# A recurrence with attention beside it: GpSimd's operations moved behind the state, values turned once per iteration

### What is the reference?

```python
def cell(h, x):
    gi = x @ W_ih + b_ih
    gh = h @ W_hh + b_hh
    r = jax.nn.sigmoid(i_r + h_r)
    z = jax.nn.sigmoid(i_z + h_z)
    n = jnp.tanh(i_n + r * h_n)
    return (1.0 - z) * n + z * h
...
q, k = apply_rope(x @ Wq), apply_rope(x @ Wk)
v = x @ Wv
attn1 = causal_attn(q1, k1, v)
attn2 = causal_attn(q2, k2, v)
attn = rms_norm(attn1 - lam * attn2, ln_w, ln_b) * (1.0 - LAMBDA_INIT)
x = x + attn @ Wo
x = x + ffn(cond2(x))          # 8 experts, one per token, ternary weights
```

### What does the change do?

GpSimd's operations are placed behind the wait for each step's state and spread over other steps. The projections are made in three steps instead of two. The new values of an iteration (32 columns) are turned once by two transposes, copied by ScalarE, and put by one DMA into a tile that stands by position, from which the products with the values read; the transpose of each unit and the once-made tile of old values are gone. The first two units' value products are made in one step, and their selection is one wider VectorE operation. The high-part reset products of the narrow iterations write 64 columns instead of 32.

```diff
--- before.py
+++ after.py
...
-        vT = view(ar_v, 0, [KC, B, T])
-        v0 = sb("v0", [P, B, KC, P])
+        vk = view(ar_v, 0, [2, B, KC, P])
+        vst = sb("vst", [P, KC * P])
...
+            def place_values(i):
+
+                sp.wait_ge(v_cp, i * U)
+                if i > 1:
+                    sp.wait_ge(o_mm, (i - 1) * U)
+                at = (i - 1) * U
+                sp.dma_start(vk[at % P:at % P + U, at // P].rearrange("t b h f -> t (b h f)"),
+                             vst[3 * COLS:P, :]).then_inc(v_in, 16)
+
+            for i in range(1, NBLK + 1):
+                if 2 <= i <= HALF:
+                    next_weights(i - 1)
+                if HALF + 2 <= i <= 3 * E + 1:
+                    next_weights(i - 2)
+                place_values(i)
...
-        L_Q, L_S, L_E, L_T, L_O, L_P = 2, 4, 5, 6, 7, 8
+        L_Q, L_S, L_E, L_T, L_O, L_P = 3, 4, 5, 6, 7, 8
...
             def keep(i, v):
 
-                past(pool, proj_mm, v(0))
-                pool.wait_ge(h_rdy, v(9))
+                pool.wait_ge(h_rdy, v(1))
+                past(pool, proj_mm, v(-8))
                 g.tensor_copy(hist[:].rearrange("p u o c -> p (u o) c"),
                               hp[:].rearrange("p u o c -> p (u o) c")[:, :, 1:3]).then_inc(hist_rdy, U)
 
             tb = lambda ap: ap.rearrange("p (t b) -> p b t", b=B)
 
-            def rope_products(i, v):
-                cs = lambda n: C[n][:, bass.ds(i * U - U, U)].unsqueeze(1).unsqueeze(3).broadcast_to([P, 4, U, B])
-                qk = lambda ap: ap.rearrange("p m (t b) -> p m t b", b=B)
+            cs = lambda i, n: C[n][:, bass.ds(i * U - U, U)].unsqueeze(1).unsqueeze(3).broadcast_to([P, 4, U, B])
+            qk = lambda ap: ap.rearrange("p m (t b) -> p m t b", b=B)
+
+            def rope_cos(i, v):
+                pool.wait_ge(qk_rd, v(0))
+                past(pool, kv_rdy, v(-8))
+                g.tensor_tensor(qk(rp[:, 0]), qk(qkv[:, 0:4, :]), cs(i, "cos"), ALU.mult).then_inc(rope_t, 4)
+
+            def rope_sin(i, v):
                 pool.wait_ge(rot_rdy, v(0))
-                g.tensor_tensor(qk(rp[:, 0]), qk(qkv[:, 0:4, :]), cs("cos"), ALU.mult).then_inc(rope_t, 4)
-                g.tensor_tensor(qk(rp[:, 1]), qk(rot[:]), cs("sin"), ALU.mult).then_inc(rope_t, 4)
-
-            def rope_sums(i, v):
+                g.tensor_tensor(qk(rp[:, 1]), qk(rot[:]), cs(i, "sin"), ALU.mult).then_inc(rope_t, 4)
+
+            def new_queries(v):
                 pool.wait_ge(rope_t, v(0))
+                past(pool, qb_rdy, v(-8))
+                g.tensor_tensor(qT[:].rearrange("p s t b -> p s (t b)"), rp[:, 0, 0:KC], rp[:, 1, 0:KC],
+                                ALU.add).then_inc(qt_rdy, U)
+                pool.wait_ge(qt_rdy, v(0))
+
+            def new_keys(i, v):
                 past(pool, s_mm, v(-8))
-                for s in range(KC):
-                    g.tensor_tensor(kT[:, s, :, bass.ds(i * U - U, U)], tb(rp[:, 0, KC + s]), tb(rp[:, 1, KC + s]),
-                                    ALU.add).then_inc(kv_rdy, 2)
+                bt = lambda ap: ap.rearrange("p s (t b) -> p s b t", b=B)
+                g.tensor_tensor(kT[:, :, :, bass.ds(i * U - U, U)], bt(rp[:, 0, KC:]), bt(rp[:, 1, KC:]),
+                                ALU.add).then_inc(kv_rdy, 4)
                 if not (isinstance(i, int) and i == 1):
-                    g.tensor_copy(maskb[:, bass.ds(i * U - 2 * U, 2 * U)], trib[:]).then_inc(kv_rdy, 2)
+                    g.tensor_copy(maskb[:, bass.ds(i * U - 2 * U, 2 * U)], trib[:]).then_inc(kv_rdy, 4)
                 else:
-                    g.tensor_copy(maskb[:, 0:U], trib[:, U:]).then_inc(kv_rdy, 2)
-                g.tensor_tensor(qT[:].rearrange("p s t b -> p s (t b)"), rp[:, 0, 0:KC], rp[:, 1, 0:KC],
-                                ALU.add).then_inc(kv_rdy, 2)
-                pool.wait_ge(kv_rdy, v(0))
-
-            def values(i, v):
-                past(pool, at_mm, v(-8))
-                for s in range(KC):
-                    g.tensor_copy(vT[:, s, :, bass.ds(i * U - U, U)], tb(qkv[:, 4 + s, :])).then_inc(v_rdy, 4)
-
-            def queries(v, s, n, recurrence):
+                    g.tensor_copy(maskb[:, 0:U], trib[:, U:]).then_inc(kv_rdy, 4)
+
+            def queries(v, s, n):
                 b, h = at_unit(n)
                 past(pool, s_mm, v(s - L_Q - 11))
-                if recurrence:
-                    pool.wait_ge(h_rdy, v(s + 1))
                 g.tensor_tensor(qb[:, n % 4], qT[:, h, :, b].unsqueeze(1).broadcast_to([P, SM, U]),
                                 C["qmask"].unsqueeze(2).broadcast_to([P, SM, U]), ALU.mult).then_inc(qb_rdy, 1)
 
@@ -511,26 +528,26 @@
                 if isinstance(i, int) and i == 1:
                     pool.wait_ge(g_p3, 12)
                 for s in range(U):
+                    if recurrence:
+                        pool.wait_ge(h_rdy, v(s + 1))
                     un = unit(s, L_Q, L, Lp)
-                    if un and s < L_Q:
-                        queries(v, s, un[0], recurrence)
+                    if s == 0 and L:
+                        keep(i, v)
+                    if s == 3 and L:
+                        rope_sin(i, v)
+                        new_queries(v)
+                    if s == 4 and L:
+                        new_keys(i, v)
+                    if un:
+                        queries(v, s, un[0])
                     if s == 2 and L:
-                        rope_products(i, v)
-                    if s == 3 and L:
-                        rope_sums(i, v)
-                        queries(v, 2, 0, recurrence)
-                    if un and s > L_Q:
-                        queries(v, s, un[0], recurrence)
-                    if s == 3 and recurrence:
-                        refill(i, v, 0, ga_used, ga_rdy)
-                    if s == 5 and L:
-                        values(i, v)
-                if recurrence:
-                    refill(i, v, 1, gb_used, gb_rdy)
-                if Lp:
-                    gather(i, v)
-                if recurrence:
-                    keep(i, v)
+                        rope_cos(i, v)
+                    if s == 1 and recurrence and not (isinstance(i, int) and i == 0):
+                        refill(i - 1, v, 1, 0, gb_used, gb_rdy)
+                    if s == 5 and recurrence:
+                        refill(i, v, 0, U, ga_used, ga_rdy)
+                    if s == 7 and Lp:
+                        gather(i, v)
 
             schedule(pool, iteration)
...
-                p, w = n % 2, 64 * (L // P) + P
+                p, w = n % 2, 64 * (L // P)
...
-                    if L == T and Lp == P and 3 <= s < 3 + B:
-                        act.wait_ge(v0_mm, s - 2)
-                        a.copy(v0[:, s - 3], bP[:, 0:D].rearrange("p (h d) -> p h d", h=KC)).then_inc(v0_cp, 1)
+                    if s == 3 and L:
+                        act.wait_ge(v_tr, v(0))
+                        if not (isinstance(i, int) and i == 1):
+                            act.wait_ge(v_in, i * 16 - 16)
+                        a.copy(vst[3 * COLS:P, :], bP[3 * COLS:P, 256:512]).then_inc(v_cp, U)
...
-
-            def add_values(v):
-
                 dve.wait_ge(qk_rd, v(0))
-                past(dve, v_rdy, v(-8))
-                nc.vector.tensor_reduce(qkv[:, 4:6], parts[:, 4:6], AX_X, ALU.add).then_inc(proj_rd, U)
                 nc.vector.stream_shuffle(rot[:].rearrange("p m c -> p (m c)"),
                                          qkv[:, 0:4, :].rearrange("p m c -> p (m c)"), swap).then_inc(rot_rdy, U)
+
+            def add_values(v):
+
+                dve.wait_ge(pv_mm, v(0))
+                past(dve, v_tr, v(-8))
+                nc.vector.tensor_reduce(qkv[:, 4:6], parts[:, 4:6], AX_X, ALU.add).then_inc(proj_rd, U)
...
             def own_products(v, s, n, L):
 
+                x = KC if n == 1 else 1
                 dve.wait_ge(o_mm, v(s - L_P - 7))
-                TT(om[:, n % 2], bO[:, 0:64].rearrange("p (h q) -> p h q", h=8),
-                   C["hmask"].unsqueeze(2).broadcast_to([P, 8, U]), ALU.mult).then_inc(o_rd, 1)
+                TT(om[:, n % 2, 0:x].rearrange("p x h q -> p (x h) q"),
+                   bO[:, 0:x * 64].rearrange("p (h q) -> p h q", q=U),
+                   C["hmask"][:, 0:x * 8].unsqueeze(2).broadcast_to([P, x * 8, U]), ALU.mult).then_inc(o_rd, x)
 
             def own_sums(v, s, n, L):
                 b, h = at_unit(n)
                 dve.wait_ge(o_rd, v(s - L_P - 7))
-                if n == 0:
+                if n == 1:
                     past(dve, aa_rdy, v(-16))
-                nc.vector.tensor_reduce(AT[:, h].rearrange("p (q b) -> p q b", b=B)[:, :, b],
-                                        om[:, n % 2].rearrange("p h q -> p q h"), AX_X, ALU.add).then_inc(att_done, 1)
+                for x in range(0 if n == 1 else h, h + 1):
+                    nc.vector.tensor_reduce(AT[:, x].rearrange("p (q b) -> p q b", b=B)[:, :, b],
```

(110 more changed lines are left out.)

### What did one profiled run look like?

How to read it: one execution, slowest core, us unless ns; L and a number is a source line. 1 busy time by engine, 2 the same in 40 slices (tenths; PEclk the granted TensorE clock), 3 DMA queues, 4 the chain that set the end, 5 groups by cost and what they waited for, 6 DMA issues and landing times.

```text
span 840.4 us, 38036 instructions
## 1 busy us (share of the span) xinstructions
PE 741.0 (88%) x12926; PEld 647.6 (77%) x12926; DVE 687.3 (82%) x3700; ACT 473.3 (56%) x1792; POOL 278.3 (33%) x692
## 2 busy tenths in 40 slices
PE   4466899999999999999999999999999998737985
PEld 2134899998899999998999999999999986515343
DVE  3845788888888888888988888888999977647695
ACT  2544366666666666666666666666565555115311
POOL 2330333334333333344333333333333341012440
PEclk9877599999999999999999999999999998655899
DMA  7100000000000000000000000000000000000000
GB/s 254 28 1 2 3 15 12 12 12 12 12 25 12 12 12 12 12 12 15 3 16 23 12 12 12 12 12 0 3 0 0 0 0 2 0 0 1 1 19 32
DMA packets 13185, 13.54 MB, mean 16 GB/s; under 512 B 2300, under 2 KB 12376, under 8 KB 13144
## 3 DMA queue, kind: packets, MB, share of 16 engines
q1 hardware_dynamic: 13144, 13.01, 5.0%
HBM read 11.96 MB, written 1.05 MB: 15 GB/s over the span
## 4 chain that ended last, share of the span: by engine, by line
PE 62%; DVE 21%; ACT 7%; issue 5%; POOL 2%; SPq 1%; DMA 1%; DVEq 0%; POOLq 0%; ACTq 0%
PE bank_A L1326 8%; PE bank_M L1313 6%; PE bank_S L1313 5%; PE bank_Z L1257 4%; PE bank_R L1275 4%; PE bank_O L1338 4%; PE bank_N L1285 4%; PE bank_P L1299 4%; PE bank_R L1257 3%; PE bank_A L1329 3%; PE bank_O L1337 2%; PE bank_R L1224 2%; DVE hp L860 2%; DVE nsum L860 2%; DVE ar_x L1008 2%
## 5 line engine op out<-in xcount | busy, mean ns | idle before, releaser
L500 POOL TENSOR_TENSOR qb<-qT,cf 128x128 f32<-128x128 f32 x256 | 120.0, 475 | 123.2 <-DVE hp L891 90.7
L1326 PE MATMUL bank_A<-Cm,pr 128*128 128x64 f32 x768 | 128.8, 277 | 0.5 <-ACT As L614 0.3
L1326 PEld LDWEIGHTS bank_A<-Cm,pr 128*128 128x128 f32 x768 | 106.8, 193 | 18.0 <-DVE Cm L930 1.2
L614 ACT COPY As<-bank_A 128x192 f32<-128x192 f32 (+1 forms) x256 | 88.1, 344 | 37.5 <-PE bank_A L1329 35.8
L1257 PE MATMUL bank_Z<-hp,whp 128*128 128x32 f16 x2048 | 93.1, 184 | 0.0
L1338 PE MATMUL bank_O<-As 128*128 128x64 f32 x512 | 92.7, 263 | 0.0
L1275 PE MATMUL bank_R<-hp,whp 128*128 128x32 f16 x2192 | 84.5, 182 | 8.5 <-DVE hp L891 6.0
L1285 PE MATMUL bank_N<-hp,whp 128*128 128x16 f16 x2048 | 89.4, 173 | 0.0
L598 ACT ACTIVATE tz<-zsum 128x8 f32<-128x8 f32 x256 | 53.8, 210 | 45.4 <-DVE zsum L860 45.4
L1338 PEld LDWEIGHTS bank_O<-As 128*128 128x128 f32 x512 | 78.9, 194 | 0.4 <-issue 0.2
L1313 PE MATMUL bank_S<-ar_k,qb 128*128 128x128 f32 (+1 forms) x256 | 74.4, 373 | 5.0 <-POOL qb L500 4.9
(11 more groups left out here) (348 smaller groups left out, 2180.6 us busy)
## 6 DMA issues: line engine op xcount, KB each, us to landing
ar_att<-in_L_ffn_wg SPq DMA_DIRECT2D x8, 256.0 KB, 2.6
ar_att<-in_L_ffn_wu SPq DMA_DIRECT2D x8, 256.0 KB, 2.7
ar_att<-in_L_ffn_wd SPq DMA_DIRECT2D x8, 256.0 KB, 2.7
xtb<-in_x SPq DMA_DIRECT2D x4, 256.0 KB, 5.0
out<-ar_v SPq DMA_DIRECT2D x32, 32.0 KB, 1.8
ar_whh<-in_L_cond_W_hh SPq DMA_DIRECT2D x1, 768.0 KB, 4.5
ar_wih<-in_L_cond_W_ih SPq DMA_DIRECT2D x1, 768.0 KB, 6.2
cf<-in_consts SPq DMA_DIRECT2D x1, 571.0 KB, 4.8
```

The source lines that it names most:

```text
L500: g.tensor_tensor(qb[:, n % 4], qT[:, h, :, b].unsqueeze(1).broadcast_to([P, SM, U]), C["qmask"].unsqueeze(2).broadcast_to([P, SM, U]), AL ...
L614: a.copy(As[:, p, 0:w], bA[:, 0:w]).then_inc(at_cp, 1)
L1326: mm(bA[:, c * 64:(c + 1) * 64], pr[:, n % 2, c * P:(c + 1) * P], Cm[:, n % 2], start=True, stop=True)
```

### What were the times without the change?

| | |
|---|---|
| time, median of 3 | 839.07 us |
| profiled execution | 842.43 us, span 840.4 us |
| TensorE busy (matmul) | 741.0 us, 88% |
| VectorE busy | 687.3 us, 82% |
| ScalarE busy | 473.3 us, 56% |
| GpSimd busy | 278.3 us, 33% |
| chain that ended last | PE 62%, DVE 21%, ACT 7%, issue 5% |
| granted TensorE clock, 100 to 400 us | 0.96 to 1.00 |
| granted TensorE clock, 400 to 680 us | 1.00 |

### What happened to the run time?

Change in run time: -0.44%.

The kernel after takes 834.73 us (median of 20 runs, 832.03 to 838.79), the one before beside it 838.94 us (20 runs, 834.71 to 844.54). The ratio is 0.9956, with a 95% interval of 0.9939 to 0.9974: 4.2 us or 0.44% faster, where 813 us was forecast. The profiled execution took 838.79 us.

A forecast was written before the change was run, and what follows sets the result against it. TensorE's queue and the chain through VectorE and ScalarE were taken as nearly equal per step. Gains of 0.52 and 0.27 us, 0.79 in each of 31 iterations, make 24 us, plus perhaps 2 after the recurrence: 813 us, range 797 to 834.

The forecast's parts named there:

- my sum: Gain per iteration: 0.52 us from transposes plus 0.27 from contention, together 0.79 us in each of 31 iterations, 24 us.
- TensorE's transposes: Eight transposes of 0.12 us leave an iteration and two are added, claimed to gain 0.52 us per iteration.
- the three steps with projections: Steps of an iteration where TensorE was to stay the limit, each gaining the whole 0.12 us, 0.36 together.
- the five others: Remaining steps of an iteration, each to gain up to 0.08 us before the state itself is awaited, 0.40 together.
- The 0.08 us: Most that a plain wide step gains: low part ready at 602.90 us, next products' weight load starts at 602.98.
- Contention with GpSimd: GpSimd's rotary products lengthen a step from 2.29 to 2.83 us; half of the 0.54, 0.27 us per iteration, gained.
- No wait on the DMA: The values' DMA starts at about step 4, needed at step 0 of the next iteration, several microseconds later; no wait.
- The wider reset products: Were to hide behind their weight loads, filling time in which TensorE would wait for the low part; no cost counted.
- The other side: Idler TensorE lowers the narrow iterations' clock; losing half a microsecond per iteration gives 855 us; slower by over 0.5%: chance 0.08.

### Why was the prediction wrong?

The forecast was 813 us, between 797 and 834; the kernel after takes 834.73 us against 838.94 before, ratio 0.9956 (0.9939 to 0.9974). The direction was right, the size was a sixth of what I named, and the time fell in the band within 0.5% to which I gave a chance of 0.07. Below, narrow iterations are those with keys of up to 128 positions (1 to 16) and wide ones those with scores 256 wide (18 to 31); step 1 is the one that leads from the state of the iteration's position 0 to that of position 1; a unit is the attention of one sequence and one half of the heads.

**The main cause.** Two large effects cancel. Moving GpSimd's operations behind the state is worth 9.9 us: put alone on the kernel before, it took 828.35 us against 838.27. The pairing of the first two units, made in one step because their values arrive late, takes back about as much: with the units unpaired (and the new values placed where nothing reads them, so that step 7 need not wait for the DMA) the kernel after took 822.92 us instead of 834.73, 11.8 us less. Everything else in the change, the transposes among it, is the way from 828.35 to 822.92 us, a gain of 5.4. The profiled executions give the same picture over iterations 1 to 30: 10.1 us less by the schedule, 3.3 less by the rest, 10.5 more by the pair. With four runs of either of these two kernels each share is known to some 5 us. The pair lengthens the step behind it from 2.22 to 2.87 us in wide iterations: the two products with the values hold TensorE, so that the next products for the reset gate start 0.34 us later, and the selection of both units' parts on VectorE delays the state's scan by 0.33 us. With only one unit selected, the step fell by 0.17.

**The pair was not in my sum.** I counted the transposes taken out and the two added, and passed over what else moved. The diff shows both halves of the cost: two products of the same step ahead of the recurrence's products in TensorE's order, and twice the selection between the candidate's scan and the state's in VectorE's. A term of nothing stood there without a reason; the runs show 0.65 us more in one step of each wide iteration and 0.41 in each narrow one, and unpairing gave back 11.8 us in all.

**TensorE's transposes.** I took 0.52 us per iteration: 0.12 us for each transpose gone in the three steps with projections, where TensorE would stay the limit, and up to 0.08 us in the five others. With one transpose per unit added back to the kernel after, a narrow iteration grew by 0.29 us and a wide one by 0.06, though the median time grew by 9.2 us (834.73 to 843.93), more than the 6.2 us that iterations 1 to 30 show. The step that failed is that TensorE would remain the limit in the three steps with projections: added there, the transposes cost 0.14 us at most in the step where TensorE was late because of the pair, and at most 0.06 us in any other. The plain steps, those without projections, gave nothing either: 2.08 us (narrow) with and without the transposes, and in step 6 of a wide iteration 2.28 in both. There the way through VectorE and ScalarE was the limit. The 0.08 us was misread: I took the time from the end of the subtraction that makes the low part to the weight load (602.90 to 602.98 us) as TensorE's delay, but most of it passes even when TensorE sits idle. In the kernel after (wide iteration 22) its weight loads had been idle for 0.47 us, and the load still starts 0.23 us after the subtraction's start:

```profile
500.07 0.17 DVE L910 TENSOR_TENSOR hp<-h,hp 128x8 f16<-128x8 f32 x1
...
500.30 0.27 PEld L1283 LDWEIGHTS bank_R<-hp,whp 128*128 128x128 f16 x8 [0.47 <-DVE hp L910]
```

In the step that I read it was 602.98 - 602.73 = 0.25 us, so TensorE was late there by 0.02.

**Contention with GpSimd.** That GpSimd's operations lengthen VectorE's and that their move gains was right; the size was wrong and differed by stage. I took 0.27 us per iteration from a wide step of 2.83 us; GpSimd's schedule alone gave 0.69 us in a narrow iteration (18.76 to 18.07) and cost 0.19 in a wide one (19.94 to 20.13). The gain is one step: 2.80 us before, 2.18 with the schedule alone, 2.07 with the whole change. In it a query product and a copy of GpSimd lay on three operations of VectorE that make the state; a scan that takes 0.18 us by itself took 0.50, and ended 0.06 us after GpSimd's operation did. The wide step of 2.83 us that I read belonged to the one iteration in which it is so long; in the others it is 2.60 to 2.66 before. It is 2.42 after, but 2.71 with the schedule alone, so what it gained came from elsewhere in the change: with VectorE's exchange of neighbours (the shuffle, which the change took out of it) put back into that step it is 2.78.

**No wait on the DMA.** Right in its effect: TensorE waited for it once, 0.3 us. But I placed its start at step 4; it is issued at the start of step 7 (518.3 us in wide iteration 23), because it waits for the last products of the iteration before, and completes at 520.57, half a microsecond after TensorE could have made unit 0's product (520.08). That lateness is why the pair exists.

**The wider reset products.** I said that the products for the reset gate, widened from 32 to 64 columns in the narrow iterations, hide. Back at 32 columns the kernel took 834.05 us (ratio 0.9937, 0.9911 to 0.9963), which can't be told from the whole change, while the narrow iteration read was 18.21 us instead of 18.40. They nearly hide: the difference is some 3 us over the narrow iterations, which the runs' medians do not resolve.

**The other side.** I named a falling clock as the way to a slower kernel. The granted clock did not fall: 1.00, the level of 2.4 GHz, from 100 to 680 us after, where it had been 0.96 from 100 to 160 us and 0.98 from 300 to 400 us before. The way that the time really took back, more work in one step's order, I had not named.

What stays open: 3.0 of the 9.2 us that the added transposes cost lie outside iterations 1 to 30; 0.08 us of the pair's cost on VectorE has no shown cause; what lengthened the wide iteration by 0.19 us with the schedule alone was not tried; and no run left unit 0's product in step 7 behind the real DMA, so whether the change could do without the pair is not known.

### What carries over to other kernels?

In a recurrence whose engines all stand near the length of the step, the sum goes over each step's order on each engine, not over an engine's work per iteration: an operation that leaves a step with slack brings little, and one that joins another ahead of the recurrence's own is paid for in every iteration (here 0.65 us in a wide one). Work that is batched because its data come late should be priced as late work, and the first question is what makes the data late: here it is a wait for old readers of the same tile. Where GpSimd and VectorE both work, look for VectorE operations with two or three times their usual duration beside a GpSimd operation, and move the latter; a later change of the steps' lengths can bring the overlap back.

### What did the runs show of the hardware that I had not expected?

VectorE's multiply-add for the update gate, with a single input of 128 x 8, is held by a GpSimd operation as the scans with two inputs in SBUF are: it took 0.40 us instead of 0.17 and ended 0.03 us behind the query product in the kernel before, and 0.02 behind in the kernel with the units unpaired. The candidate's scan, with one input from PSUM, ran in its 0.25 us beside a GpSimd product, as the timeline of the kernel after shows (narrow iteration 8, step 4):

```profile
224.40 0.46 POOL L517 TENSOR_TENSOR qb<-qT,cf 128x128 f32<-128x128 f32 x1
...
224.59 0.25 DVE L879 TENSOR_TENSOR_SCAN nsum<-d0n,bank_N 128x48 f32<-128x48 f32 x1
```

So in this kernel a GpSimd operation can be laid beside that scan. And TensorE, 89% busy by the page of the kernel after, took one more fp32 transpose of 0.12 us per unit, 0.96 us per iteration, for 0.29 us in a narrow iteration and 0.06 in a wide one.

The time before the first iteration of the attention also varies between kernels whose code there is nearly the same: the first eight steps took 40.51 us before, 39.96 after, and between 36.37 and 42.12 in the experiments, so one profiled execution of each kernel does not resolve 2 us of the whole.
